# Retention and mixture-of-experts kernel: fp32 heads kept in SBUF, feature-major residual, 64-token chunks

### What is the reference?

```python
xn = layernorm(x)                                  # x: 1 x 2048 x 128
def attn(x):                                       # two layers, 16 heads of 8
    for i in range(2):
        q, k, v, xo = split(layer_norm(x, ln1[i]) @ proj_w[i] + proj_b[i], 4)
        scores = (q @ k.T) * D                     # D[h, n, m] = gamma_h ** (n - m) for n >= m, else 0
        ret = (scores @ v) * silu(xo)
        x = x + ret @ reto_w[i] + reto_b[i]
        h = layer_norm(x, ln2[i])
        x = x + gelu(h @ ffn1_w[i] + ffn1_b[i]) @ ffn2_w[i] + ffn2_b[i]     # 128 -> 512 -> 128
    return layer_norm(x, lnf)
def moe(x):                                        # 8 experts of width 256, top 2, and 2 shared units
    h = silu(x @ w1[e].T + b1[e]) * (x @ w3[e].T + b3[e])
    return sum(cw[:, e] * (h @ w2[e].T + b2[e])) + shared(x)
out = x + attn(xn) + moe(xn)
```

### Which lines change?

q and k stay fp32 and in SBUF: four small transfers for each tile put q into zeroed head columns (`q_heads`), and two put v into the other 64 partitions (`v_turned`). Chunks are 64 tokens, with two heads stacked on the partitions of a score bank; scores are multiplied by a decay table (three banks on VectorE, one copied by ScalarE and multiplied by GpSimd). The residual is kept with features on the partitions; from the second norm on, a tile is turned to get the sums of squares (ScalarE), GpSimd takes the root, and TensorE spreads the result back as rows. The entry norm is still taken with tokens on the partitions. Every product is one fp32 product. Chunk states come from one scan instruction, and the keys and values of layer 1 from one product of 256 columns for a 128-token tile. Each engine has its own written-out list of steps, with the PSUM bank of each. The diff, cut to its core:

```diff
-K_PARTS, Q_PARTS = (0, 1, 2, 0, 1, 0), (0, 0, 0, 1, 1, 2)
-SLOT_RUNS = ((0, 3), (3, 5), (5, 6))
...
+QUADS = 4
+QH = HEADS // QUADS
+QP = P // QUADS
+CH = 64
+SIDES = P // CH
+CHUNKS = MT // CH
...
+PE = """
+    warm.0 warm.1 cbias/0 warm.2 warm.3 warm.4 spread.0.0/1 fold_ffn.0/2 q.0.0/3 k.0.0/4 v.0.0/5 spread.1.0/6 turn_k.0.0/0
+    x.0.0/1 q.1.0/3 v.1.0/4 spread.3.0/6 x.1.0/5 k.1.0/1 score.0.0.0/0346 q.3.0/5 spread.2.0/1 fold.1/0 kv.0.0/63 pv.0.0.0
+    v.3.0/5 q.2.0/4 score.0.0.1/0136 centre.3/5 turn_k.1.0/2 k.3.0/4 centre.0/6 fold_rows.1/0 up.0.1/5 pv.0.0.1
...
-            def write_stacks(step):
-                t, l = step[1:]
-                c = columns_of(l)
-                for n, of in enumerate((K_PARTS, Q_PARTS)):
-                    sp.wait_ge(third_ready.sem(step, n), third_ready.at(step, n))
-                    for a, b in SLOT_RUNS:
-                        first, count = of[a], b - a
-                        source = parts[:, n, first:first + (1 if of[a:b] == (first,) * count else count), c]
-                        sp.dma_start(stacks_of(t, l)[n, a:b].rearrange("s p n -> p s n"),
-                                     source.broadcast_to([P, count, source.shape[-1]])).then_inc(stacks_written[n].sem, 16)
-            def fetch_stacks(step):
-                t, l = step[1:]
-                n = heads_of(t, l)
-                before = [x for x in STEPS[:AT[step]] if x[0] == "score" and heads_of(*x[1:3]) == n]
-                if before:
-                    sp.wait_ge(scored.sem, scored.at(before[-1], HALVES))
-                for qk in range(2):
-                    sp.wait_ge(stacks_written[qk].sem, stacks_written[qk].at(("parts", t, l), 16 * STACK_WRITES))
-                    for half in range(HALVES):
-                        source = stacks_of(t, l)[qk, :, half * HALF_ROWS:(half + 1) * HALF_ROWS].rearrange("s (d h) n -> s d h n", h=HALF_HEADS)
-                        sp.dma_start(heads_in(t, l, qk)[rows_of_half(half)].rearrange("p h n -> p (h n)"),
-                                     source.rearrange("s d h n -> s d (h n)")).then_inc(stacks_fetched[n].sem, 16)
...
+                if step[0] == "q":
+                    t, l = step[1:]
+                    n, c = seq(t, l) % 2, cols_of(l)
+                    user = user_before(t, l)
+                    if user:
+                        wait_made(sp, ("score", *user, 1))
+                    else:
+                        sp.wait_ge(s_filled.sem, s_filled.at(("fill", 1)))
+                    made.wait_taken(sp, step)
+                    for j in range(QH):
+                        sp.dma_start(q_heads[j::QH, n, j, c], qT[j::QH, n, c]).then_inc(q_heads_ready[n].sem, 16)
+                elif step[0] == "v":
+                    t, l = step[1:]
+                    n, i = seq(t, l) % 2, slice(chunks_of(l)[0], NT)
+                    user = user_before(t, l)
+                    if user:
+                        sp.wait_ge(other_side_ready.sem, other_side_ready.at(("v_turn", *user)))
+                    made.wait_taken(sp, step if l == 0 else ("kvtok", LAST, 1))
+                    for a in range(SIDES):
+                        sp.dma_start(v_turned[side(1 - a), n, i], v_source(t, l)[side(a), i]).then_inc(v_turned_ready[n].sem, 16)
...
+                elif kind == "turn_r":
+                    t, w = step[1:]
+                    i = slice(rows_of(w)[0], NT)
+                    if w == 4:
+                        pool.wait_ge(squared.sem, squared.at(step))
+                    else:
+                        made.wait_taken(pool, step)
+                    pool.tensor_scalar(var_eps[:, t, w, 0, i], square_sums[:, t, w, i], 1.0 / P, EPS, ALU.mult, ALU.add).then_inc(eps_added.sem, 1)
+                    pool.wait_ge(eps_added.sem, eps_added.at(step))
+                    pool.tensor_tensor(rstd[:, t, w, 0, i], var_eps[:, t, w, 0, i], minus_half[:, 0, i], ALU.pow).then_inc(rstd_ready.sem, 1)
...
+                elif kind == "score":
+                    t, l, g = step[1:]
+                    mine = scores[:, score_slot(step), QUADS - 1]
+                    made.wait_taken(pool, step, QUADS - 1)
+                    pool.wait_ge(s_decays, 16)
+                    pool.tensor_tensor(mine, mine, over(decays_s[:, QUADS - 1], 2 * SIDES), ALU.mult).then_inc(masked.sem, 1)
...
+                elif kind == "turn_r":
+                    t, w = step[1:]
+                    wait_made(act, step)
+                    for i in rows_of(w):
+                        p = tile_of(bank(step), i)
+                        ins = act.activation(unused[:, i - rows_of(w)[0]] if w == 4 else p, p, ACT.Square, accum_out=square_sums[:, t, w, i:i + 1])
+                    ins.then_inc(squared.sem if w == 4 else made.done[made.bank(step)], 1)
...
-                elif kind == "carry":
-                    t, l = step[1:]
-                    slot = slot_of(t, l)
-                    shared.wait_taken(dve, (("state", t, l), 0))
-                    for i in range(NT if t < LAST else NT - 1):
-                        dve.wait_ge(state_ready.sem, state_ready.at(step, i))
-                        to = state[:, slot, i + 1] if i + 1 < NT else state[:, slot_of(t + 1, l), 0]
-                        dve.scalar_tensor_tensor(out=to, in0=state[:, slot, i], scalar=col("decay_chunk"),
-                                                 in1=chunk_kv[:, share_of(t, l), i], op0=ALU.mult, op1=ALU.add).then_inc(state_ready.sem, 1)
-                elif kind == "score":
...
+                elif kind == "spread":
+                    t, w = step[1:]
+                    c = norm_cols(w)
+                    wait_made(dve, step)
+                    wait_ring(dve, step)
+                    g = col("ln1_g", 1) if w == 1 else col("ln2_g", 0 if w == 2 else 1)
+                    taken(step, 0, dve.scalar_tensor_tensor(out=normed(step)[:, c], in0=res[:, t, c], scalar=g, in1=bank(step)[:, c],
+                                                            op0=ALU.mult, op1=ALU.mult))
...
+                        dve.tensor_tensor_scan(state[:, n].rearrange(flat), carry_decay[:].rearrange(flat), kv_in[:].rearrange(flat), 0.0,
+                                               ALU.mult, ALU.add).then_inc(state_ready.sem, 1)
...
+                elif kind == "score":
+                    wait_made(dve, step)
+                    wait_scores_read(dve, step)
+                    dve.wait_ge(s_decays, 16)
+                    for r in range(QUADS - 1):
+                        p = bank(step, r).rearrange("p (c n) -> p c n", c=2 * SIDES)
+                        taken(step, r, dve.tensor_tensor(scores[:, score_slot(step), r], p, over(decays_s[:, r], 2 * SIDES), ALU.mult))
...
-            def split_product(step, j, turned, piece, block, cols):
-                l, s = step[2], set_of(turned)
-                weights_split(pe, ("weights", piece, l))
-                to = use(step, j)[:, cols]
-                first = where_w[piece][0] + block * P
-                hi, lo = [parts[:, l, first:first + P] for parts in (layer_hi, layer_lo)]
-                pe.wait_ge(h_hi_ready.sem(turned), h_hi_ready.at(turned))
-                pe.matmul(to, hi, hT_hi[s][:, cols], start=True, stop=False)
-                pe.matmul(to, lo, hT_hi[s][:, cols], start=False, stop=False)
-                pe.wait_ge(h_lo_ready.sem(turned), h_lo_ready.at(turned))
-                pe.matmul(to, hi, hT_lo[s][:, cols], start=False, stop=True).then_inc(shared_ready, 1)
...
-                        parts = ((up_hi, xnT_hi), (up_lo, xnT_hi), (up_hi, xnT_lo))
-                        for b, (w, xt) in enumerate(parts):
-                            ins = pe.matmul(to[:, n * OWN:(n + 1) * OWN], tile_of(w[:, u % UP_RING, n], k), xt[:], start=(b == 0), stop=(b == len(parts) - 1))
...
+                if kind == "warm":
+                    pe.wait_ge(s_zeros, 1)
+                    done(pe.matmul(ret[:], zeros[:, 0:P], zeros[:], start=True, stop=True))
...
+                elif kind == "centre":
+                    t = step[1]
+                    to = product(step)
+                    pe.wait_ge(based_ready.sem, based_ready.at(("base", t)))
+                    for i in range(NT):
+                        ins = pe.transpose(tile_of(to, i), tile_of(res[:, t], i), col("ident"))
+                    done(ins)
+                elif kind == "spread":
+                    t, w = step[1:]
+                    to = product(step)
+                    if w == 0:
+                        pe.wait_ge(normed_ready.sem, normed_ready.at(("norm", t)))
+                    else:
+                        pe.wait_ge(rstd_ready.sem, rstd_ready.at(("turn_r", t, w)))
+                    for i in range(norm_cols(w).start // P, NT):
+                        rows = tile_of(norm_tok[:, norm_slot(t)], i) if w == 0 else rstd[:, t, w, 0, i:i + 1].broadcast_to([P, P])
+                        ins = pe.transpose(tile_of(to, i), rows, col("ident"))
```

(207 more changed lines are left out.)

1513 lines of the change are left out of this document (675 added, 838 removed).

### Where does the old version spend its time?

One profiled execution on the slowest core, in us unless ns is written; L12 is line 12 of the kernel. 1 busy time (PEld: TensorE's weight loads), 2 busy tenths in 40 slices (PEclk: granted clock), 3 DMA queues, 4 the chain that ended last, 5 costly groups with the idle time before them and its releaser, 6 DMA issues.

```text
span 258.6 us, 4645 instructions; the slowest of 8 cores (246.7 to 258.6 us)
## 1 busy us (share of the span) xinstructions
PE 160.4 (62%) x1716; PEld 128.9 (50%) x1716; DVE 154.8 (60%) x393; ACT 109.9 (43%) x198; POOL 103.4 (40%) x96
## 2 busy tenths in 40 slices
PE   0045330098852079965810897898988728977693
PEld 0024220066641058853610676685966725966592
DVE  2179993049973047999440576683499551398735
ACT  0564850156230068541210573367672443651280
POOL 6278350066670031383110512569376700375112
PEclk9999655559985558997775589997999986999999
DMA  6972943100754401205433300000402450002000
GB/s 124 285 261 68 209 108 114 57 3 1 243 170 150 148 24 38 88 0 196 131 118 139 123 32 0 3 1 4 122 3 61 126 155 27 3 1 84 0 3 20
DMA packets 15694, 22.24 MB, mean 86 GB/s; under 512 B 1136, under 2 KB 12792, under 8 KB 14904
## 3 DMA queue, kind: packets, MB, share of 16 engines
q1 hardware_dynamic: 15368, 20.98, 27.2%
q10 hardware_dynamic: 304, 0.97, 1.5%
HBM read 14.73 MB, written 7.21 MB: 85 GB/s over the span
## 4 chain that ended last, share of the span: by engine, by line
PE 30%; DMA 28%; DVE 23%; issue 6%; SPq 5%; POOL 3%; ACT 3%; DVEq 0%; ACTq 0%; POOLq 0%
DMA heads<-stacks 18%; PE shared_p L1283 6%; DMA stacks<-parts 6%; PE scores_p L1240 4%; SPq L702 4%; PE shared_p L1181 4%; PE shared_p L1184 3%; DVE normed_rest L935 3%; DVE state L1105 3%; PE shared_p L1182 3%; DMA heads<-own_stacks 3%; PE shared_p L1161 2%; PE shared_p L1169 2%; DVE parts L621 2%; SPq L716 2%
## 5 line engine op out<-in xcount | busy, mean ns | idle before, releaser
L784 POOL TENSOR_TENSOR scores<-scores,small_s 128x512 f32<-128x512 f32 x35 | 38.9, 1126 | 82.5 <-ACT scores L854 82.5
L1240 PE MATMUL scores_p<-heads 48*128 48x128 bf16 x288 | 21.1, 248 | 54.9 <-DMA heads<-stacks 38.0
L1112 DVE TENSOR_TENSOR scores<-scores_p,small_s 128x512 f32<-128x512 f32 x37 | 24.2, 683 | 42.3 <-PE scores_p L1240 42.3
L854 ACT ACTIVATE scores<-scores_p 128x512 f32<-128x512 f32 x35 | 19.7, 594 | 65.3 <-PE scores_p L1240 65.1
L1240 PEld LDWEIGHTS scores_p<-heads 48*128 48x128 bf16 x288 | 12.7, 105 | 65.1 <-DMA heads<-stacks 39.2
L1256 PE MATMUL ret_p<-scores,v_heads 128*32 128x128 f32 x576 | 22.4, 305 | 1.0 <-DVE scores L1112 1.0
L761 POOL TENSOR_TENSOR rstd_rest<-var_eps_rest,minus_half 128x4 f32<-128x4 f32 (+1 forms) x10 | 9.6, 957 | 29.5 <-DVE var_eps_rest L923 29.5
L1256 PEld LDWEIGHTS ret_p<-scores,v_heads 128*32 128x32 f32 x576 | 17.0, 122 | 4.1 <-issue 1.8
L647 POOL TENSOR_TENSOR res<-res,small_s 128x512 f32<-128x512 f32 (+1 forms) x10 | 13.2, 1316 | 12.9 <-ACT res L803 4.8
L1126 DVE TENSOR_TENSOR res<-shared_p,res 128x512 f32<-128x512 f32 (+1 forms) x10 | 6.4, 638 | 19.2 <-PE shared_p L1283 12.1
L1283 PE MATMUL shared_p<-layer_s,gelus 128*128 128x128 f32 x144 | 17.1, 276 | 0.0
(11 more groups left out here) (137 smaller groups left out, 407.5 us busy)
## 6 DMA issues: line engine op xcount, KB each, us to landing
heads<-stacks SPq DMA_DIRECT2D x16, 384.0 KB
stacks<-parts SPq DMA_DIRECT2D x8, 384.0 KB, 3.6
up_landed<-in_up SPq DMA_DIRECT2D x10, 256.0 KB, 2.9
stacks<-parts SPq DMA_DIRECT2D x8, 256.0 KB, 4.1
w_s<-in_w SPq DMA_DIRECT2D x10, 128.0 KB, 2.7
x_in<-in_x SPq DMA_DIRECT2D x4, 256.0 KB, 9.6
stacks<-parts SPq DMA_DIRECT2D x8, 128.0 KB, 5.0
small_s<-in_small ACTq DMA_DIRECT2D x1, 864.5 KB, 9.0
```

The lines of the kernel that those rows point to most:

```text
L784: pool.tensor_tensor(mine, mine, over(col("causal"), GH), ALU.mult).then_inc(masked.sem(step, n), 1)
L854: act.activation(scores[:, score_place(step, n)], bank_of_scores(n), ACT.Copy).then_inc(copied.sem, 1)
L1112: dve.tensor_tensor(scores[:, score_place(step, n)], bank_of_scores(n), over(col("causal"), GH), ALU.mult).then_inc(masked.sem(step, n), 1)
L1240: ins = pe.matmul(scores_p[:, n, j * P:(j + 1) * P], k_head, q_head, start=True, stop=True)
```

### What were the times without the change?

| what | value |
|---|---|
| time, median of 3 runs | 260.95 us (258.57 to 261.87) |
| profiled execution, the slowest core's span | 258.6 us (the other cores from 246.7 us) |
| PE busy | 160.4 us, 62% |
| DVE busy | 154.8 us, 60% |
| ACT busy | 109.9 us, 43% |
| POOL busy | 103.4 us, 40% |
| moved by DMA | 22.24 MB |
| chain that ended last | PE 30%, DMA 28%, DVE 23% |

### What was expected?

TensorE was taken to set the time, less by its work than by waits for stacks fetched through DRAM. 13 us of start, 152 us for 144 us of work at a clock near 0.95, and 28 us of waits gave 193 us, range 174 to 218.

### What happened to the run time?

New time over old: 0.605, so faster.

The kernel after takes 157.08 us (156.73 to 158.59), the one before on the same chip 261.87 us (258.57 to 266.75): a ratio of 0.605, with a 95% interval of 0.601 to 0.609. It is 40% faster. The prediction was 193 us, with 174 to 218 us as its range: the direction was right, and the gain was half as large again as forecast (about 105 us, not 69), outside the range.

A forecast was written before the change was run, and what follows sets the result against it.

The forecast's parts named there:

- The trip is what bounds the kernel, and goes: TensorE's 38.0 us of idle time ending with bf16 stack fetches; small transfers inside SBUF replace the trip through DRAM.
- Single fp32 products for the triple ones: On TensorE, about 30 products of 512 columns save 12 us and the 40 expert products of 256 columns 14 us.
- Small matmuls: On TensorE, weights times values falls from 22.4 to perhaps 13 us; about 1,900 small records add 10 us, taken to overlap better.
- TensorE's work: 144 us: TensorE's whole work: 160 - 12 - 14 - 9 + 5 + 4 + 10 = 144 us.
- the transposes: On TensorE, some 22 more transposes, adding 5 us of work.
- the warm-up: On TensorE, a warm-up that adds 4 us of work.
- 13 us of start: At the kernel's start, 13 us until TensorE's first real product; 16 of the first 20 us were idle before.
- 8 us of low clock: Over TensorE's work, a clock near 0.95 makes 152 us of the 144 us.
- 28 us of waits: Waits of TensorE that the order leaves, from norm chains through ScalarE and GpSimd and the last norm: 28 us.
- the norm chain through ScalarE and GpSimd: PE, ScalarE, GpSimd, PE, VectorE in turn; feared, with non-overlapping small matmuls, to idle TensorE for most of layer 0.
- The strongest way to the other side: Norm chain and non-overlapping small matmuls idle TensorE through most of layer 0: about 270 us; slower by over 2% got 0.05.

### Why was the prediction wrong?

The change takes 40% off, from 261.87 to 157.08 us. **Main cause: TensorE stopped waiting.** Its idle time went from 98.2 to 12.1 us, 86.1 of the 101.8 us between the profiled spans; its work only from 160.4 to 144.7 us. Two things did that, the end of the trip through DRAM and the new steps and layout. By this table they are of about equal size and add up:

| | old steps and layout | new steps and layout |
|---|---|---|
| with the round trip through DRAM | 257.3 us | 199.7 us |
| without it | 208.5 us | 157.1 us |

All four have single fp32 products; the old kernel with its triple products took 261.6 us in this comparison. The table is not clean in two places. The old kernel without the trip fetches prepared numbers in one hop and also leaves out the rounding of q and k. The trip put into the new kernel is one of six copies of q, which moves about as many bytes as the old one, and its list also waits 14.7 us for a buffer that nobody reads.

- *The trip is what bounds the kernel, and goes.* Right. With it alone taken out (no stacks written, the heads fetched in one hop from prepared numbers) the old kernel went from 261.6 to 222.9 us, so 38.7 of the 43.8 us of waits named after it came back; with the six-fold trip put back the new one went from 157.1 to 199.7 us. The waits for VectorE and ScalarE stood nearly as before (scores 9.2 and 9.8 us, first norm 13.3 and 13.7 us). And the trip is more bytes and queue than distance: with a single copy of q sent through DRAM and back the new kernel took 166.1 us, 9.0 us more (on another chip; 7 us by the ratios).
- *Single fp32 products for the triple ones: 12 us of work less for the layers and 14 us for the experts.* Wrong: TensorE saved next to nothing. The prediction added up the mean durations of three records (3 x 455 ns), but such records overlap. The 120 records of the experts' triple products kept TensorE busy for 18.45 us together, the 80 of the fp32 ones for 20.02 us. With this part of the change alone TensorE's busy time went from 160.4 up to 167.0 us and the time from 261.6 to 257.3 us, while VectorE's busy time fell from 154.8 to 135.1 us; with trip and rounding gone as well, TensorE's busy time was 156.9 us, against 160.5 us with triple products and no trip.
- *Small matmuls: values 9 us less, all small ones 10 us more.* Wrong. By their groups scores, values, states and `inter` took 55.9 us before and 33.2 us after, 22.7 us less (54.0 and 32.5 us where overlaps are counted once), for 1,840 records: 18 ns each, where the forecast amounts to 57 us, 31 ns each. Scores and values in 32-row or 32-column pieces run side by side: a score record of 128 columns took 20 ns of the engine, a full-size one of 128 columns 119 ns (17.1 us for 144 of them in the kernel before). The Trainium skill says so in "TensorE: Matmul & The Clock Gate", Part 3: small matmuls addressed to different pieces of the array run concurrently; the trace agrees, with score records that last 279 ns and come every 20 ns.
- *TensorE's work: 144 us.* Measured 144.7 us, but by luck: the 26 us that the fp32 products were to save did not come, the small matmuls took 22.7 us less where 1 us more was forecast, and these two errors nearly cancel. The smaller terms were off too: the transposes took 16 to 17 us in both kernels, not 5 us more, and the warm-up took 6.2 us, not 4.
- *The sum added 13 us of start, 8 us of low clock and 28 us of waits to that work: 193 us.* **This is the step that failed.** In place of these 49 us TensorE was idle for 12.1 us in all. The start was as long as forecast, with the first projection at 13.8 us, but it was counted twice, since the warm-up of 6.2 us lies inside it: only 5.0 of the first 20 us were idle. The 144.7 us of busy time already hold what the clock costs (0.978 to 0.989 on average). And the 28 us of waits that "the order leaves" had no row behind them: from 60 to 140 us TensorE was busy 80.0 of 80.0 us, and the norm chain through ScalarE and GpSimd, named as the danger, never showed in its waits. The 4 us behind TensorE's last instruction are the last adds on VectorE and the store of the result.
- *The strongest way to the other side, idle TensorE at a clock near 0.6.* It did not come. It did with the six-fold trip put back: busy 9.1 of 20 us at a clock of 0.59, from 40 to 60 us.

Why so few waits are left is argued and not shown. The three other engines had fallen from 154.8, 109.9 and 103.4 us of busy time (VectorE, ScalarE, GpSimd) to 89.6, 77.9 and 52.5 us, and with that much room each planned list can keep something ready in front of TensorE. No kernel had the old work in the new lists, or the new work in the old ones.

What stays open: how the 51.4 us between the old and the new steps without a trip divide among lists, chunk layout, feature-major residual and norms. Some 3 to 4 us of them are the fetches of prepared heads that the old steps still had: without them too the old kernel took 205.5 us. The traces say only where they lie (of 49.9 us between the profiled spans): 21.4 us are idle time of the first 40 us, 16.3 us later idle time, 12.2 us work. None of these parts was tried alone.

### What carries over to other kernels?

When TensorE is idle for over a third of the time, take the engine's own work as the floor and ask for every added microsecond of wait which engine or queue will cause it; a round allowance for waits hides the gain. Work that overlaps is not priced by adding mean durations: take the time in which any of the records runs, here 18.5 us and not 35.2 us. A round trip through DRAM is paid in the queue that carries it: one copy cost 9 us, six copies with the list held behind them cost 43 us. And work taken off VectorE in front of a wait is worth little: 19.7 us less of it, with the trip in place, came with 4.3 us less time.

### What did the runs show of the hardware?

A small instruction of VectorE can be held until a GpSimd memset ends. With 8,192 elements a partition filled by GpSimd in one instruction, a 4-element `var_eps` took 5.11 us and ended with it; in the kernel after the same instruction took 2.35 us behind a shorter memset, and 0.20 us a little later with GpSimd on other work (start us, us, engine, line; first the old steps without fetches, then the kernel after):

```profile
4.37 6.93 POOL L719 MEMSET heads<- 128x8192 f32 x1
...
6.21 5.11 DVE L847 TENSOR_SCALAR var_eps<-mean_var 128x4 f32<-128x4 f32 x1
```

```profile
5.61 2.35 DVE L747 TENSOR_SCALAR var_eps<-mean_var 128x4 f32<-128x4 f32 x1
...
9.88 0.20 DVE L747 TENSOR_SCALAR var_eps<-mean_var 128x4 f32<-128x4 f32 x1
```

```profile
4.43 3.51 POOL L493 MEMSET v_heads<- 128x4096 f32 x1
```

4.37 + 6.93 = 11.30 and 6.21 + 5.11 = 11.32 us; 4.43 + 3.51 = 7.94 and 5.61 + 2.35 = 7.96 us. The `bn_stats` and `bn_aggr` that ran beside the same memsets were not slower (0.87 and 0.38 us for four, inside and outside). This fits the Trainium skill, "SBUF — State Buffer", section "Who interferes with whom": copies, casts and `tensor_scalar` can, when their operands meet certain conditions, take a port pair that GpSimd shares, and whoever comes second waits for the other's whole instruction. The trace agrees, as both ends fall within 0.02 us of each other. Early constants on GpSimd are therefore not free, even where nobody waits for their result: in the old steps the first transposes then waited 16.4 us for their norm, where they had waited 11.6 us without the 8,192-element memset.

A product of 256 columns split into three float32r records is no dearer for TensorE than one fp32 product, which is two records: 40 of the first kept it busy for 18.45 us (0.46 us each), 40 of the second for 20.02 us (0.50 us each).
